# A graph block kernel: the second batch's first p on VectorE, and ScalarE's function table asked for early

### What does this kernel compute?

```python
d2 = sq[:, :, None] + sq[:, None, :] - 2.0 * jnp.einsum('bdn,bdm->bnm', xyz, xyz)   # xyz: 2 x 512 x 512
_, idx = jax.lax.top_k(-d2, 8)                       # 8 neighbours of each of the 512 points
for i in range(4):                                   # all of it twice, with the same xyz and w
    p = jnp.where(points >= 0, points, 0.01 * points)   # points: 2 x 256 x 512
    g = p gathered by idx                            # shortened here: (2, 256, 8, 512)
    c = jnp.einsum('oi,bin->bon', w[i], p)
    gn = jnp.einsum('oi,bikn->bokn', w[i], g)
    points = (c + gn.sum(axis=2)) / 9.0 + points
```

### What does the change do?

For batch 1, p = max(0.01 x, x) is made by one VectorE operation for each of its two tiles; before, ScalarE made Relu(x) and Relu(-0.01 x), and GpSimd subtracted them. Batch 0 keeps the old way. The constant `taken_bias` is written by ScalarE as its first instruction, where GpSimd had filled it, so that ScalarE's function table is asked for before any input has landed. Counts of `consts_ready` fall by one, and two waits on it go.

```diff
@@ gpsimd
             nc.gpsimd.memset(ident[:, :], 0.0).then_inc(consts_ready, 1)
-            nc.gpsimd.memset(taken_bias[:, :], TAKEN_BIAS).then_inc(consts_ready, 1)
-            pool.wait_ge(consts_ready, 2)
+            pool.wait_ge(consts_ready, 1)
...
             first_p(0)
-            first_p(1)
             late_keys(1)
@@ scalar
+            nc.scalar.mul(taken_bias[:, :], nc.const_aps.tensor(1.0, [P, 1], F32), TAKEN_BIAS).then_inc(bias_ready, 1)
+            act.wait_ge(bias_ready, 1)
             act.wait_ge(first_loaded, 16)
...
             copy_keyT(0, 1)
-            first_parts(1, 0)
             copy_keyT(0, 2)
-            first_parts(1, 1)
             copy_keyT(0, 3)
...
             late_right(1)
-            act.wait_ge(consts_ready, 3)
             make_near(0, 0)
@@ vector
             def half_norms(b):
-                dve.wait_ge(consts_ready, 3)
+                dve.wait_ge(consts_ready, 2)
...
+            def first_p(b, t):
+                dve.wait_ge(x_loaded[b], 16)
+                nc.vector.scalar_tensor_tensor(
+                    out=p_up[b][:, t, :], in0=x_sb[b][:, t, :], scalar=SLOPE, in1=x_sb[b][:, t, :],
+                    op0=ALU.mult, op1=ALU.max).then_inc(p_ready[b], 1)
...
             nearest(0, 3)
+            first_p(1, 0)
             diag_keys(1)
             right_keys(1, 0)
             nearest(1, 0)
             right_keys(1, 1)
+            first_p(1, 1)
             nearest(1, 1)
@@ tensor
                 if r == 0:
-                    pe.wait_ge(consts_ready, 3)
                     spread_norms(0)
```

More of the change, by code:

```diff
@@ L125, in graph_blocks_kernel @@
         consts_ready = sem("consts_ready")
+        bias_ready = sem("bias_ready")
         diag_done = sems("diag_done", B)
```

### What does the profiler show before the change?

How to read it: one execution, slowest core, us unless ns; L and a number is a source line. 1 busy time by engine, 2 the same in 40 slices (tenths; PEclk the granted TensorE clock), 3 DMA queues, 4 the chain that set the end, 5 groups by cost and what they waited for, 6 DMA issues and landing times.

```text
span 131.8 us, 2219 instructions
## 1 busy us (share of the span) xinstructions
PE 128.4 (97%) x777; PEld 114.5 (87%) x777; DVE 95.4 (72%) x173; ACT 90.2 (68%) x168; POOL 54.4 (41%) x57
## 2 busy tenths in 40 slices
PE   7999999999999999999999999999999999999991
PEld 3999977888899889988998899889988998899881
DVE  0396897893767977787778778876887698759701
ACT  0818998998676866776677667766766676677640
POOL 2004994895357035603550365036503740374000
PEclk9999999999999999999999999999999999999999
DMA  3999093232000000000000000000000000000044
GB/s 102 288 370 351 10 77 80 42 80 42 0 5 0 0 0 0 0 0 0 0 0 0 0 0 0 5 0 0 0 0 0 0 0 0 0 5 0 0 159 159
DMA packets 7462, 5.85 MB, mean 44 GB/s; under 512 B 4640, under 2 KB 5664, under 8 KB 7456
## 3 DMA queue, kind: packets, MB, share of 16 engines
q1 hardware_dynamic: 7456, 5.77, 15.8%
HBM read 3.67 MB, written 1.05 MB: 36 GB/s over the span
## 4 chain that ended last, share of the span: by engine, by line
PE 97%; DVE 0%; issue 0%; DVEq 0%
PE bank L709 43%; PE bank L650 20%; PE bank L657 10%; PE bank L604 7%; PE bank L642 5%; PE bank L610 5%; PE bank L617 3%; PE bank L740 2%; PE bank L720 1%; PE bank L636 1%; PE bank L624 1%; DVE x_sb L589 0%; DVEq L588 0%
## 5 line engine op out<-in xcount | busy, mean ns | idle before, releaser
L221 POOL TENSOR_TENSOR p_mid<-p_hi,p_neg_lo 128x512 fp32r<-128x512 f32 x28 | 36.3, 1296 | 51.1 <-DVE p_neg_lo L517 51.1
L709 PE MATMUL bank<-near,proj_hi 128*128 128x512 f32 x124 | 38.5, 392 | 0.0
L709 PE MATMUL bank<-near,proj_lo 128*128 128x512 f32 x124 | 38.2, 389 | 0.0
L517 DVE SCALAR_TENSOR_TENSOR p_neg_lo<-p_hi,p_up 128x512 fp32r<-128x512 f32 x28 | 19.4, 693 | 15.4 <-ACT p_hi L350 14.7
L350 ACT ACTIVATE p_hi<-p_up 128x512 fp32r<-128x512 f32 x28 | 17.7, 632 | 16.4 <-DVE p_up L510 16.4
L709 PEld LDWEIGHTS bank<-near,proj_lo 128*128 128x128 f32 x124 | 23.3, 188 | 5.0
L709 PEld LDWEIGHTS bank<-near,proj_hi 128*128 128x128 f32 x124 | 22.8, 188 | 4.3
L359 ACT CAST proj_hi<-xyz_sb 128x512 fp32r<-128x512 f32 x28 | 17.2, 620 | 8.7 <-DVE xyz_sb L525 8.7
L510 DVE SCALAR_TENSOR_TENSOR p_up<-bank,p_slope 128x512 f32<-128x512 f32 x28 | 19.2, 686 | 3.2 <-ACT p_slope L346 3.2
L650 PE MATMUL bank<-w_neg_lo,p_neg_lo 128*128 128x256 f32 x112 | 21.4, 283 | 0.0
L650 PE MATMUL bank<-w_hi,p_hi 128*128 128x256 f32 x112 | 21.4, 283 | 0.0
(11 more groups left out here) (62 smaller groups left out, 115.6 us busy)
## 6 DMA issues: line engine op xcount, KB each, us to landing
xyz_sb<-in_ctx_dram SPq DMA_DIRECT2D x7, 256.0 KB, 6.2
x_sb<-in_x_dram SPq DMA_DIRECT2D x2, 512.0 KB, 5.8
out_dram<-x_sb SPq DMA_DIRECT2D x3, 256.0 KB, 2.0
w_sb<-in_fside_BxSxS_dram SPq DMA_DIRECT2D x2, 256.0 KB, 6.4
xyz_sb<-in_ctx_dram SPq DMA_DIRECT2D x2, 128.0 KB, 2.2
out_dram<-x_sb SPq DMA_DIRECT2D x2, 128.0 KB, 1.7
markedT<-marked SPq DMA_TRANSPOSE x8, 2.5
```

The costliest lines, as they stand in the source:

```text
L221: nc.gpsimd.tensor_tensor(p_mid[b][:, t, :], p_hi[b][:, t, :].bitcast(F32), p_neg_lo[b][:, t, :].bitcast(F32), ALU.add).then_inc(p_mid_rea ...
L517: nc.vector.scalar_tensor_tensor(out=p_neg_lo[b][:, t, :], in0=p_hi[b][:, t, :].bitcast(F32), scalar=UP, in1=p_up[b][:, t, :], op0=ALU.mul ...
L709: mm = nc.tensor.matmul(points[b][o][:, :], part[:, m, rows(o)], near[b][:, m, :], start=False, stop=(h == 1 and part is proj_lo[b] and i ...
```

### How long did it take before?

| | |
|---|---|
| median of 3 runs | 133.75 us (133.39 to 134.78) |
| the profiled execution's own time | 133.62 us |
| its span in the profile | 131.8 us |
| busy: PE, DVE, ACT, POOL | 128.4, 95.4, 90.2, 54.4 us |
| chain that ended last | PE 97% |
| waits of PE | 0.8 us in all, one, at the start |
| granted TensorE clock | 1.00 throughout |
| first p, one Relu on ACT (L334, L335) | 0.63 us |
| first p, four subtractions on POOL (L239) | 5.00 us |

### What did the forecast say?

The prediction took TensorE to bound the kernel, with 97% of the span; the removed work, the early table and the new operations summed as 0 + 0 + 0, no change: 133.7 us expected, between 133.2 and 134.3 us.

### What happened to the run time?

Run time stayed within half a per cent, up by 0.31%.

| | before | after |
|---|---|---|
| median, 20 runs each | 133.77 us | 134.32 us |
| lowest to highest | 133.39 to 134.78 | 133.49 to 135.86 |
| profiled execution, its time / span | 133.62 / 131.8 us | 134.40 / 132.6 us |
| ratio after / before, 95% interval | | 1.0031 (1.0015 to 1.0046) |

The account below looks back on a forecast made before the run.

Parts of the forecast that it names:

- TensorE bounds the kernel: From first loads to end: TensorE has 97% of the span, idle only 0.8 us at the start; only its waits count.
- The Relus and subtractions taken away: Four Relus on ScalarE and two GpSimd subtractions removed; they feed products long after p is there: worth 0.
- The early table: At the start: first splits about 1.3 us earlier, but ScalarE waits for the last xyz tile until 7.03: worth 0.
- The first new operation fits its gap: Before the diagonal keys at 21.30: VectorE idle 0.56 us, at most 0.1 us more needed; keys' transposes load in time.
- The second new operation: Ahead of the maximum at 24.71: 0.69 us less 0.30 idle, about 0.1 overlap, delays everything behind by 0.2 to 0.4 us.
- The last diagonal add of near1: Second batch's near: add ended at 33.31, TensorE takes near1 up at 33.78; 0.47 us slack holds, so cost 0.
- The way named as the strongest one to slower: Marks' DMA transposes collide, delay 1 us or more, TensorE waits 0.5 us or more for near1: 134.6 us.

### Why the prediction failed

The main cause of the measured loss of 0.3%: VectorE pauses at the 64th recorded instruction of its stream, waits counted. The change put two instructions ahead of the maximum over the second batch's second keys, and so put that maximum at the 64th place, right behind a wait, where nothing covers the pause. It started 1.19 us behind the keys for 0.78 before, 0.41 us late. From it hang the last marks, their transpose, the last near tile on ScalarE, and all that ScalarE does next, and this chain has no slack against TensorE: in nine profiles a load of the first looped block (batch 1, `w_mid`) came 10.28 to 10.30 us behind the start of that near tile, wherever the tile stood. With none of the change and two one-column memsets added to the kernel before, the maximum was late by the same 0.41 us and the kernel took 134.25 us beside 133.67, a ratio of 1.0036 (1.0017 to 1.0055); the change itself has 1.0031 (1.0015 to 1.0046).

Point by point:

- TensorE bounds the kernel, so only a wait of TensorE costs. Right: 97% of the chain in both.
- The Relus and subtractions taken away are worth nothing. Borne out: ScalarE lost 1.3 us of work and GpSimd 2.1, and the keys that GpSimd makes came 0.32 us later, with TensorE, not earlier.
- The early table is worth nothing. No gain or loss was found: with the early table alone put into the kernel before, it took 133.96 us beside 133.94, 1.0013 (0.9980 to 1.0045). The time doesn't exclude a loss of 0.3%, but VectorE's maximum came 0.78 us behind the keys as before, and the stretch from the first mix load to the batch-1 `w_mid` load was 12.25 us for 12.20. The first splits did come 1.26 us earlier in the changed kernel (3.55 for 4.81).
- The first new operation fits its gap. Right: the keys behind it and their transposes are 0.32 and 0.33 us later than before, which is the shift that TensorE itself had from the start.
- The second new operation delays the maximum by 0.2 to 0.4 us. With four tiny instructions added to the changed kernel, which put the pause elsewhere, the operation's own price was 0.21 us, inside the forecast. In the kernel as changed the delay was 0.41, and the pause, which the prediction did not have, alone makes all of it: with the operation moved elsewhere, the 0.41 stayed. The two overlap; they don't add.
- The last diagonal add of near1, the second batch's near, had 0.47 us of slack before TensorE took it up, "which holds". This is the step that failed. For that one reader the slack just held: the add moved by 0.47 us beyond the common shift of 0.32, and TensorE took near1 up 0.38 us later than before, 0.06 beyond it. But the same near tile stands in ScalarE's list ahead of the first `p_slope` of the loop. ScalarE waited for the tile's DMA before (0.41 us) and more after (0.59), so `p_slope` went from 32.67 to 33.47 us, and `p_hi` and `main_up` of that block followed. TensorE waited for them at 41.47 and 41.95 us, 0.17 and 0.19 us of recorded idle. Its stretch from the first mix load to the batch-1 `w_mid` load grew from 12.20 to 12.68 us. With four tiny instructions added to the changed kernel, so that the maximum was only 0.21 us late, the near tile was 0.26 us late and the stretch 0.25 us longer than before. With the second operation done twice, the maximum was 0.67 us later than in the changed kernel and the stretch 0.63 us longer, there mostly by a wait of 0.72 us for near1 itself. So even the forecast 0.2 to 0.4 us of delay should have been carried into the sum: this step made it zero, and the pause put the delay at the top of what was forecast.
- The way named as the strongest one to slower, transposes that collide and stretch the delay, is not what happened: the last near tile started 7.39 us behind the maximum in the changed kernel and 7.33 before.
- The likeliest time, 133.7 us, was 0.6 us low, and 134.32 lies just above the range.

The start of the kernel is a trap for whoever compares two profiles: the two spans differ by 0.8 us, of which 0.32 were there before VectorE's part of the change could act, because TensorE's pace doubled at 6.2 us before and at 6.7 in the changed kernel, and the first diagonal product started 0.12 us later. The clock column of the profile prints 1.00 from the start, and before's "1.00 throughout" was read from it; but the trace's list of granted clocks begins only with full clock (2.4 GHz) at 6.12 us in before and 6.62 in the changed kernel, and the loads come every 0.213 us up to there and every 0.112 us after, as at 1.2 and 2.4 GHz. The Trainium skill, "TensorE: Matmul & The Clock Gate", Part 1, says that the array starts at half its clock and is let go by activity, at a moment that differs from run to run of one kernel; the two paces and the first entry of the list agree.

What the pause is wasn't shown. The evidence is its place and its size: it follows the count of instructions, not an operation or a semaphore. With two tiny instructions added to the kernel before it appeared ahead of the maximum. With three added to the changed kernel whose second operation had been moved, the maximum was back at 0.78 us from 1.19. The Trainium skill, "Runtime: NRT & Kernel Launch", section "Instruction fetch mechanics", describes refills of an engine's instruction memory in blocks of 256 instructions, mostly hidden; no run here shows a block end at the 64th. One sign in the traces points to the loading of instructions all the same. An 8 KB packet of the instruction queue q14 starts when just 64 of VectorE's recorded instructions have started (65 in one case): at 25.86 us in before, at 26.18 in the changed kernel, and at 24.23 with four tiny instructions added to that one, where the 64th comes 1.6 us sooner. It is so in eight of the nine profiles; in the one with the second operation done twice the packet starts when 60 have started. No run changed the loading itself, so the cause of the pause stays open.

### What carries over to other kernels?

An operation's slack has to be read for every reader of what it delays, and for every instruction that stands behind those readers in their engines' lists; the reader on the bottleneck engine is only one of them. When a delay doesn't match the time of what was put in, move the operation elsewhere and look whether the delay stays: here it stayed, and two one-column instructions in the old kernel reproduced it. The maximum behind a wait paid here for its position in the stream, so a change of a few tenths of a per cent may be a matter of counting rather than of work.

### What did the hardware show that was not expected?

- VectorE pauses at its 64th recorded instruction (waits and the two start-up entries counted). Where that is a maximum right behind a wait, it started 0.41 us late (four kernels, among them one with only two tiny instructions added). Where it is an operation without a wait of its own, the record is 0.27 us longer (0.95 for 0.68). Where it is a match-replace behind a value load, nothing shows.
- The releaser that a profile names for an idle engine can be long done: ScalarE's copy had ended 0.55 us before the maximum that it was said to release; in the kernel before it was 0.13 us.
- The moment at which TensorE's pace doubled lay between 4.2 and 9.7 us of the span in nine profiles, of kernels whose work up to there hardly differs; in the two latest, 9.1 and 9.7 us, TensorE had also waited for a tile's DMA near 5 us. An early one doesn't always pay: in the kernel before with two tiny instructions, with the pace doubled by 5.5 us, TensorE reached the second batch's first tile before its DMA had landed, and its loads sat idle for 0.55 us until 13.21. With the early table alone, doubled at 5.6 us, there was no such wait.
